# A longer loop body for three engines in the second layer of a graph network

### What does this kernel compute?

```python
edge_index = jnp.stack([src, dst])
h = jnp.maximum(_layernorm(x), 0.0)
x = x + L0(h, src, dst)        # mean of h[src] over the edges of each dst, then h @ W parts
h = jnp.maximum(_layernorm(x), 0.0)
x = x + L1(h, edge_index, ...)

# L1, the layer that the change is in
h_raw = x @ W.T + b
h_dir = h_raw / jnp.maximum(jnp.linalg.norm(h_raw, axis=-1, keepdims=True), 1e-12)
h = h_dir * (jax.nn.sigmoid(x @ mag_w.T + mag_b) * 1.5)
scores = h[src] @ a_s + h[tgt] @ a_t
mx = jnp.maximum(segment_max(scores, tgt), -1e9)
ex = jnp.exp(scores - mx[tgt])
attn_weights = ex / (segment_sum(ex, tgt)[tgt] + 1e-10)
agg = segment_sum(h[src] * attn_weights[:, None], tgt)
h_poincare = _expmap0(h + agg)      # then cut to a norm of at most 0.95
```

### Which lines change?

The body of the loop in `one_ahead` is 24 groups instead of four, so that VectorE, TensorE and ScalarE make 4 turns instead of 24. The groups, their buffers and their semaphores are the same. The loops of GpSimd and SyncE stay as they are.

```diff
         METAS = 7
+        ROUNDS = 6
+        assert FULL % ROUNDS == 0
         LINKED = 10
 
         def one_ahead(eng, visits):
 
-            with eng.Fori(0, FULL) as r:
-                for k in range(SLOTS):
-                    n = k + 1
-                    visits(r, k, r * SLOTS + k, (r + n // SLOTS, n % SLOTS, r * SLOTS + n))
+
+            with eng.Fori(0, FULL // ROUNDS) as t:
+                for j in range(ROUNDS * SLOTS):
+                    n = j + 1
+                    visits(t * ROUNDS + j // SLOTS, j % SLOTS, t * (ROUNDS * SLOTS) + j,
+                           (t * ROUNDS + n // SLOTS, n % SLOTS, t * (ROUNDS * SLOTS) + n))
             for g in range(FULL * SLOTS, GROUPS):
                 n = g + 1
                 visits(FULL, g - FULL * SLOTS, g, (n // SLOTS, n % SLOTS, n) if n < GROUPS else None)
```

### Where does the old version spend its time?

One profiled execution on the slowest core, in us unless ns is written; L12 is line 12 of the kernel. 1 busy time (PEld: TensorE's weight loads), 2 busy tenths in 40 slices (PEclk: granted clock), 3 DMA queues, 4 the chain that ended last, 5 costly groups with the idle time before them and its releaser, 6 DMA issues. The chain is left out here.

```text
span 4388.5 us, 83036 instructions
## 1 busy us (share of the span) xinstructions
PE 3211.1 (73%) x9817; PEld 2009.7 (46%) x9817; DVE 2626.3 (60%) x9422; ACT 1817.7 (41%) x5295; POOL 3092.0 (70%) x3264
## 2 busy tenths in 40 slices
PE   2377777777776776767388878878888888887850
PEld 2255555454554554445244545444444554554430
DVE  8566666676665666666355555555555555555558
ACT  4122222122221221211266666666656666666656
POOL 2677777777777777777477666777777777777735
PEclk8688888799787887887676576676766667667765
DMA  7544444444444444444244333434444344444439
GB/s 248 156 136 130 135 134 130 131 135 134 133 133 129 133 132 130 132 133 130 75 110 107 99 100 101 104 102 104 106 104 104 104 104 106 105 107 108 109 92 272
DMA packets 353331, 546.16 MB, mean 124 GB/s; under 512 B 154503, under 2 KB 248665, under 8 KB 352981
## 3 DMA queue, kind: packets, MB, share of 16 engines
q0 software_dynamic: 154080, 413.45, 34.8%
q1 hardware_dynamic: 136149, 63.55, 5.7%
q10 hardware_dynamic: 62784, 66.45, 4.5%
HBM read 487.36 MB, written 57.41 MB: 124 GB/s over the span
## 5 line engine op out<-in xcount | busy, mean ns | idle before, releaser
L882 POOL DMA_INDIRECT ring<-table,idx_st x3126 | 2961.6, 947 | 1140.1 <-issue 900.7
L1479 PE MATMUL bank<-ring,onehot 128*128 x3320 | 1472.9, 582 | 147.9 <-ACT onehot L1538 107.3
L1671 DVE SCALAR_TENSOR_TENSOR acc<-acc,fcol,bank 128x257 f32 x1660 | 800.3, 482 | 686.3 <-PE bank L1479 530.9
L1479 PEld LDWEIGHTS bank<-ring,onehot 128*128 128x128 f32 x3320 | 786.8, 270 | 559.8 <-issue 480.8
L1240 DVE TENSOR_TENSOR acc<-acc,bank 128x257 f32 x1660 | 700.4, 422 | 551.1 <-PE bank L1151 482.7
L1538 ACT ACTIVATE onehot<-work,wcol,nwcol 128x128 f32<-128x128 f32 x1660 | 802.6, 483 | 353.3 <-DVE acc L1671 336.1
L1151 PE MATMUL bank<-ring,onehot 128*128 x1760 | 642.8, 484 | 396.3 <-DMA ring<-table,idx_st 168.1
L1531 ACT ACTIVATE work<-iota,loc_st 128x128 f32<-128x128 f32 x1660 | 634.1, 388 | 15.0 <-ACT nwcol L1522 0.2
L1151 PEld LDWEIGHTS bank<-ring,onehot 128*128 128x128 f32 x1760 | 362.0, 231 | 586.4 <-issue 558.2
L1151 PE MATMUL bank<-ring,extra 128*128 x1560 | 534.0, 448 | 112.1 <-DVE onehot L1248 77.5
L1151 PEld LDWEIGHTS bank<-ring,extra 128*128 128x128 f32 x1560 | 299.4, 217 | 282.4 <-issue 251.2
(11 more groups left out here) (290 smaller groups left out, 2838.7 us busy)
## 6 DMA issues: line engine op xcount, KB each, us to landing
ring<-table,idx_st POOLq DMA_INDIRECT x3126
table<-work ACTq DMA_DIRECT2D x98, 129.0 KB
ring<-in_x SPq DMA_DIRECT2D x14, 896.0 KB, 6.3
table<-ring ACTq DMA_DIRECT2D x14, 896.0 KB, 4.5
mid<-work ACTq DMA_DIRECT2D x98, 128.0 KB
ring<-table SPq DMA_DIRECT2D x14, 896.0 KB
ring<-mid SPq DMA_DIRECT2D x14, 896.0 KB, 7.4
work<-table ACTq DMA_DIRECT2D x97, 128.0 KB
```

Of the source, the lines that this page charges most:

```text
L882: pool.indirect_dma_start(ring[:, at:at + width], None, table, bass.IndirectOffsetOnAxis(idx_st[k][:, i:i + 1], 0)).then_inc(signal, 16)
L1479: nc.tensor.matmul(psum[VB[(k + i) % VIS]][:, 0:ACW], onehot[(k + i) % 4][:, :], ring[:, bass.ds(at, ACW)], start=True, stop=True).then_in ...
L1671: nc.vector.scalar_tensor_tensor(at, at, fcol[u][:, i:i + 1], psum[VB[(k + i) % VIS]][:, 0:ACW], ALU.mult, ALU.add).then_inc(s_acc1, 1)
```

### How long did it take before?

| | |
|---|---|
| median of 3 runs | 4395.82 us |
| profiled execution | 4390.8 us, span 4388.5 us |
| mean granted TensorE clock | 0.737 |
| instructions | 83036 |
| busy: PE, DVE, ACT, POOL | 73%, 60%, 41%, 70% of the span |
| first and last L1567 (one for each group of the second layer's loop) | at 2209.7 us and 4185.8 us, 95 of them |

### What did the forecast say?

The prediction took the visits of TensorE, VectorE and ScalarE to bound the second layer, GpSimd close behind. Twenty fewer jumps give 61 us, up to 96 with lost lead, capped near 80; it took 65 us: 4331 us, range 4306 to 4368.

### Did it help?

The edit saved 1.3% of the run time.

The kernel after the change takes 4331.83 us (median of 4 runs, 4326.77 to 4349.3) against 4395.4 us before, a ratio of 0.9865 with a 95% interval of 0.983 to 0.99: 63.6 us less. The profiled execution took 4327.4 us, with a span of 4325.7 us.

What follows compares the result with a forecast made beforehand.

Steps and rivals of the forecast that it cites:

- The 3.1 us of idle time per jump: Second layer, VectorE ahead of a group's first instruction: 24 jumps back cost about 73 us, 3.1 us each; twenty fewer give 61 us.
- the 65 us chosen: Whole kernel: the gain taken, between 61 us for twenty fewer jumps and a cap of about 80 us, giving 4331 us.
- The visits, not the gathers, set the pace before: Second layer: visits of TensorE, VectorE and ScalarE set the pace, 20.8 us a group against 20.0 us for 16 gathers.
- TensorE and ScalarE stand still with it: Second layer, jump back: VectorE idles 4.91 us against 1.24 us in other groups, and TensorE and ScalarE stand still with it.
- The lost lead of about 1 us per jump, "up to 96 us": Second layer, after a jump: engines lose about 1 us of lead on each other, raising the gain to up to 96 us.
- GpSimd as the cap at 80 us: Second layer: GpSimd's waits for TensorE less gather issue, 78 us, limit what the layer can lose to about 80 us.
- TensorE's clock takes a few us back: TensorE, after the change: being fuller, it may run at a lower granted clock and take a few us back.
- The rival, that the long body starves the engines of instructions (4478 us): Second layer: 98 groups each 1.5 us longer for instruction fetching lose 147 us against 65 us; chance of slower 0.07.

### Why the prediction held, and which of its steps did not

**The main cause.** The kernel got 63.6 us faster (4395.4 to 4331.83 us) because VectorE jumps back 3 times instead of 23 in the second layer (4 turns instead of 24; the last branch of a loop falls through). After each jump VectorE started nothing of the next turn for about 3 us, and the groups of visits with a jump lasted 23.70 us where the others lasted 20.14 us. That it waits for its instructions is read from the instruction queue: in the trace before, a packet of q14 starts 1.0 to 1.7 us after each of the 23 branches and ends 1.4 to 2.0 us after it, and the next turn begins at 2.8 to 3.5 us. With eight groups to VectorE's turn such a packet follows only 11 of TensorE's 22 jumps between 2300 and 4100 us, those at which VectorE jumps too. With the long body for VectorE alone the kernel took 4334.17 us; with the long body for TensorE and ScalarE alone, 4391.3 us, no change (ratio 0.9999, 0.9983 to 1.0014); with VectorE alone at 12 turns, 4355.65 us.

**The time: held.** Predicted were 4331 us with a range of 4306 to 4368 us; measured were 4331.83 us. The 3.1 us of idle time per jump, worked out from VectorE's 188.3 us ahead of the first instruction of a group, was the right size: that idle time fell by 60 us, and the long body for VectorE alone gave 60 us. Its 73 us belong to 23 jumps and not to the 24 that the forecast counted, which makes 3.2 us a jump and 63 us for 20 fewer instead of 61. That the 65 us chosen came within 2 us of the 63.6 us measured is luck: the interval of the measured gain runs from 44 to 75 us.

**The visits, not the gathers, set the pace before: held.** With two of 16 gathers left out the kernel before took 4395.1 us, ratio 1.0005. The forecast put a group of visits at 20.8 us, but 95 starts enclose only 94 groups: it is 21.0 us, against 20.0 us for 16 gathers.

**"TensorE and ScalarE stand still with it": held, but the jumps of all three were counted as what is removed.** Those two engines paid nothing for their own short jumps (0.21 and 0.24 us) and waited only for VectorE. Their part of the change brings nothing. It even makes their three remaining jumps slow, 3.7 to 5.1 us for TensorE's branch. That can't be seen in the time: VectorE stands still at the same moment, and the group with the branch of 5.1 us lasted 22.7 us, the shortest of the three.

**The lost lead of about 1 us per jump, "up to 96 us": mis-sized.** It came from one jump whose group lasted 25.2 us. The mean of all 23 was 23.70 us, 3.55 us above the other groups, so the upper figure should have been 71 us. One group is a poor sample when the groups without a jump range from 18 to 22 us.

**GpSimd as the cap at 80 us: not what acted.** With two of 16 gathers left out the changed kernel took 4329.29 us, about as with all of them (4331.83 us). The bound itself is real, since in a kernel where VectorE has 377 instead of 513 instructions in a turn the layer ran at 20.04 us per group, the pace of the gathers. But from the fifth group on that is 1864 us, and the changed kernel's stretch is 1898 us, 34 us above it. Of the 71 us the stretch shows 57, because the 90 groups without a jump lasted longer than before, 20.31 us against 20.14 us. A part is one group of 26.1 us in the trace after, in which VectorE waited 4.4 us for gathered rows. The rest is small but stands in every trace: such groups lasted 20.21 to 20.32 us in the four kernels where VectorE has a body of eight or 24 groups (with two of 16 gathers left out too, 20.27 us), and 20.07 to 20.18 us in the three where it has its body of four groups and makes every addition in its place. Why is not shown.

**TensorE's clock takes a few us back: did not happen.** The granted clock was 0.67 of full speed from 2300 to 4100 us before and 0.68 after.

**The rival, that the long body starves the engines of instructions (4478 us): did not happen.** More is fetched, but it arrives in time between the jumps. The DMA of instructions from 2300 to 4100 us (packets, MB, share of 16 engines' time), in the kernel before:

```profile
q14 instruction: 128, 1.05, 0.2%
```

after the change:

```profile
q8 instruction: 62, 1.02, 0.2%
q14 instruction: 153, 1.25, 0.2%
```

and with the long body for VectorE alone:

```profile
q14 instruction: 96, 0.79, 0.1%
```

Before, q8 has no packet in this stretch, and it has 62 as soon as TensorE's loop is long, also when only TensorE's and ScalarE's are (60). That q8 is TensorE's follows from the sizes: 1.02 MB for 3.7 turns of TensorE's 3961 instructions (weight loads and matmuls counted apart) is 70 bytes for each, and so is q14's 0.79 MB for 3.7 turns of VectorE's 3058 with the long body for VectorE alone. So TensorE's body of 663 instructions was kept from turn to turn and its body of 3961 is not. VectorE's body was fetched in every turn before the change as well, as the packet after each jump shows; with 18 jumps fewer in the stretch and the long body for VectorE alone q14 has 32 packets less. The long body therefore brings VectorE no fetching that it did not have, and saves it the wait at 20 jumps.

The Trainium skill, page "Runtime: NRT & Kernel Launch", section "Instruction fetch mechanics", has a rule for this: an engine holds 512 instructions, TensorE 2048, in two pages that are read ahead in order, and a taken branch to a page that isn't held stalls the engine for a fetch. The runs agree for TensorE (663 instructions in a turn: branch of 0.21 us; 3961: 3.8 us) and for ScalarE (308: 0.24 us; 1833: 3.0 us). They agree for VectorE at 119 instructions and at 513 and above. Whoever takes 512 for the length of a body that is kept is wrong at 377, where VectorE stood 3.06 us, as long as at 513: here the measurement decides. Whether the start of that body lay outside the two pages held, because of where it lies and of what was read ahead, no run shows.

### What carries over to other kernels?

Look at what each engine does at the jump back of its own loop: the gap between the branch and the next instruction, and whether the other engines wait for it there. Lengthen the body only for the engine whose jump is followed by such a gap and on whose result the others wait; the number of its jumps times the length of the gap is a fair price. A body that an engine keeps (its jump shows no gap) should stay as it is, because making it longer can turn a free jump into a slow one, as it did for TensorE (0.21 us to 3.8 us) and ScalarE (0.24 us to 3.0 us); here it could not be seen in the time, with three such jumps and VectorE standing still at the same moment.

### What was not expected?

- The gap at a jump doesn't grow with the body. VectorE's next turn began 3.06, 2.98, 2.97 and 2.98 us after the branch (medians) at 377, 513, 1022 and 3058 instructions in a turn, and after 0.3 us at 119. ScalarE's began after 0.24 us at 308. Where between 119 and 377 VectorE's limit lies, and why ScalarE's 308 are kept, was not tried.
- The first layer has the same gap. In the trace before, VectorE executes 534 instructions in a turn of that layer's loop, and its next turn begins 3.9 us after the branch (median of 21 jumps), where TensorE's and ScalarE's begin after 0.3 us. Whether a longer body would gain there was not tried.
- With VectorE adding to one place (377 instructions in a turn), TensorE's granted clock was 0.82 of full speed from 2300 to 4100 us instead of 0.67, with slightly more matmuls in the stretch (4216 against 4024). Part of that kernel's faster groups (18.88 us against 20.14 us) may come from this clock rather than from the instructions left out; the runs don't separate the two.
- An experiment can give the time that a theory asks for while the theory is wrong: 4297 us lay in the range for "the jump is gone", and only the jump itself, still followed by 3.06 us in which VectorE began nothing, showed that it was not.
